# A two-layer graph network: three loads begun at slot 19, and two low parts made on GpSimd

### What does this kernel compute?

```python
h = relu(layernorm(x))
weight = einsum('rb,bio->rio', w_comp, bases)          # 8 bases, 512 x 512
h_rel = einsum('ni,rio->rno', h, weight)
msg = h_rel[etype, src] * edge_weight
x = x + segment_sum(msg, dst) + h_bias

h = relu(layernorm(x))
loops = arange(n); row = concat(src, loops); col = concat(dst, loops)
deg = segment_sum(ones, row); dis = rsqrt(deg)
g = h @ W.T + b
x = x + relu(segment_sum((dis[row] * dis[col])[:, None] * g[row], col))
```

### What was edited?

Four edits. SyncE waits for a new semaphore before it copies x to its DRAM copy `x_base`; TensorE raises it with the first matmul of slot 19 (13 + 6). As the queue goes in order, everything behind it starts later too: the second load of W1, the biases, the first tiles of `x_base`, and the later type rows. The low parts of bases 4 and 6 are made by GpSimd, after it has issued the gathers of slots 34 and 38. For those two, ScalarE scales the f32 base in place and then copies it to the high part, two passes where there was one. Whoever waits for low parts waits for both semaphores. Two semaphores of VectorE's `layer1` become the general link of its chain, which is the same wait.

```diff
+        KEEP_AT = S0[1] + 6
+        POOL_BASES, POOL_AT = (4, 6), (LAST[1] + 10, LAST[1] + 14)
...
+        def low_made(eng, n):
+
+            by_pool = sum(b in POOL_BASES for b in range(n))
+            if n > by_pool:
+                eng.wait_ge(s_blo, n - by_pool)
+            if by_pool:
+                eng.wait_ge(s_blo_pool, by_pool)
...
             load_types(1)
+
+            sp.wait_ge(s_keep, 1)
             sp.dma_start(xbase_d[:, :], x[:, :]).then_inc(s_xbase, 16)
...
             for s in range(SL):
                 gather(s)
+                if s in POOL_AT:
+                    n = POOL_BASES[POOL_AT.index(s)]
+                    pool.wait_ge(s_bhi, n + 1)
+                    g.tensor_tensor(base_hl[:, n, 1, :, :], base_in[:, n + 2, :, :], base_hl[:, n, 0, :, :],
+                                    ALU.subtract).then_inc(s_blo_pool, 1)
...
                 if r == 2:
-                    act.wait_ge(s_blo, NB)
+                    low_made(act, NB)
...
                 if n >= 2:
-                    act.wait_ge(s_blo, n - 1)
+                    low_made(act, n - 1)
+                if n in POOL_BASES:
+
+                    a.activation(base_in[:, n + 2, :, :], base_in[:, n + 2, :, :], ACT.Copy,
+                                 scale=scale[:, SC_BASE:SC_BASE + 1]).then_inc(s_bscaled, 1)
+                    act.wait_ge(s_bscaled, POOL_BASES.index(n) + 1)
+                    a.copy(base_hl[:, n, 0, :, :], base_in[:, n + 2, :, :]).then_inc(s_bhi, 1)
+                    return
...
-                v.tensor_tensor(x1, x1, hb_t[0:r, :], ALU.add).then_inc(s_hb, 1)
-                dve.wait_ge(s_hb, q + 1)
+                link(v.tensor_tensor(x1, x1, hb_t[0:r, :], ALU.add))
...
-                        split_base(k)
+                        if k not in POOL_BASES:
+                            split_base(k)
...
-                        mm(there, gath[:, s % UN, D * t + P * f:D * t + P * (f + 1)], sel_parts[:, here, k, 0:NB * w, u],
-                           start=first and t == 0 and u == 1, stop=True, skip_group_check=True)
+                        last = mm(there, gath[:, s % UN, D * t + P * f:D * t + P * (f + 1)], sel_parts[:, here, k, 0:NB * w, u],
+                                  start=first and t == 0 and u == 1, stop=True, skip_group_check=True)
+                        if s == KEEP_AT and f == n_mm == 0:
+                            last.then_inc(s_keep, 1)
...
-                        pe.wait_ge(s_blo, b + 1)
+                        low_made(pe, b + 1)
```

More of the change, by code:

```diff
@@ L406, in gnn_kernel @@
         s_xbase = sem("s_xbase")
+        s_keep = sem("s_keep")
         s_ohlt = sem("s_ohlt")
@@ L461, in gnn_kernel @@
         s_blo = sem("s_blo")
+        s_blo_pool = sem("s_blo_pool")
         s_wtr = sem("s_wtr")
@@ L465, in gnn_kernel @@
         s_xb = [sem("s_xb0"), sem("s_xb1")]
-        s_hb = sem("s_hb")
         s_x1 = sem("s_x1")
@@ L471, in gnn_kernel @@
         s_sd1 = sem("s_sd1")
-        s_rcp1 = sem("s_rcp1")
+        s_bscaled = sem("s_bscaled")
         s_nmr1 = sem("s_nmr1")
@@ L1210, in _ @@
                 dve.wait_ge(s_any_xi, 1)
-                v.tensor_copy(deg[:, :], any_deg)
+                v.tensor_copy(deg[:, :], any_deg).then_inc(s_keep, 1)
                 for i in range(NT):
@@ L1304, in layer1 @@
                 dve.wait_ge(s_sd1, q + 1)
-                v.reciprocal(rstd[0:r, q:q + 1], rstd[0:r, q:q + 1]).then_inc(s_rcp1, 1)
-                dve.wait_ge(s_rcp1, q + 1)
+                link(v.reciprocal(rstd[0:r, q:q + 1], rstd[0:r, q:q + 1]))
                 v.scalar_tensor_tensor(nmr[0:r, q:q + 1], mv[0:r, q, 0:1], -1.0, rstd[0:r, q:q + 1],
```

### What does the profiler show before the change?

One profiled execution on the slowest core, in us unless ns is written; L12 is line 12 of the kernel. 1 busy time (PEld: TensorE's weight loads), 2 busy tenths in 40 slices (PEclk: granted clock), 3 DMA queues, 4 the chain that ended last, 5 costly groups with the idle time before them and its releaser, 6 DMA issues.

```text
span 615.0 us, 15718 instructions
## 1 busy us (share of the span) xinstructions
PE 499.2 (81%) x5824; PEld 317.1 (52%) x5824; DVE 329.2 (54%) x948; ACT 152.4 (25%) x273; POOL 341.8 (56%) x466
## 2 busy tenths in 40 slices
PE   3032573989899899999999999999897866989996
PEld 1021462656566556656655566556464545545442
DVE  8685668857853356755557446545542221544121
ACT  2590535523320122322212203202210000341021
POOL 3105657777567766757747677677676777200000
PEclk9655765899999999999999999999897997889999
DMA  8879996488777977868958778788788787323043
GB/s 270 269 285 350 388 335 205 133 231 233 221 214 222 269 218 213 271 187 232 280 144 265 225 213 266 218 236 271 213 252 252 218 240 235 98 69 103 2 99 69
DMA packets 50866, 133.98 MB, mean 218 GB/s; under 512 B 10031, under 2 KB 16288, under 8 KB 50726
## 3 DMA queue, kind: packets, MB, share of 16 engines
q0 software_dynamic: 27040, 99.60, 54.3%
q1 hardware_dynamic: 22796, 32.16, 16.5%
q10 hardware_dynamic: 954, 1.13, 0.6%
HBM read 124.32 MB, written 11.10 MB: 220 GB/s over the span
## 4 chain that ended last, share of the span: by engine, by line
PE 53%; DMA 15%; DVE 10%; issue 8%; POOL 8%; ACT 4%; ACTq 1%; DVEq 0%; POOLq 0%
PE PS L1548 22%; PE PS L1528 17%; DMA gath<-rows_layer,srcs 12%; POOL gath L729 7%; PE PS L1625 7%; PE PS L1568 4%; DVE room_b L1246 1%; DMA edge_records<-room_c 1%; DMA w1t<-edge_records,w1t 1%; DVE zt L1246 1%; PE PS L1534 1%; ACT room_b L837 1%; ACT room_b L848 1%; PE PS L1557 1%; DVE room_b L1282 1%
## 5 line engine op out<-in xcount | busy, mean ns | idle before, releaser
L729 POOL DMA_INDIRECT gath<-rows_layer,srcs x335 | 333.6, 996 | 168.6 <-issue 96.7
L1528 PE MATMUL PS<-sel,gath 128*128 128x48 f16 (+7 forms) x4020 | 299.6, 207 | 58.0 <-DMA gath<-rows_layer,srcs 33.9
L1528 PEld LDWEIGHTS PS<-sel,gath 128*128 128x128 f16 x4020 | 233.9, 103 | 172.2 <-issue 95.8
L1548 PE MATMUL PS<-room_b,zt 128*128 128x512 f16 x480 | 167.8, 391 | 0.7 <-DMA gath<-rows_layer,srcs 0.6
L1548 PE MATMUL PS<-room_b 128*128 128x512 f16 (+1 forms) x480 | 152.8, 387 | 1.7 <-DMA gath<-rows_layer,srcs 1.4
L1152 DVE TENSOR_TENSOR masks<-iota_n,dloc 128x24 bf16<-128x24 f32 (+12 forms) x92 | 18.1, 197 | 103.5 <-issue 60.7
L1534 PE MATMUL PS<-oh_ad,gath 128*128 128x30 bf16 (+7 forms) x335 | 65.0, 194 | 0.0
L788 ACT CAST val<-val_f 128x64 f16<-128x64 f32 x42 | 11.0, 261 | 204.1 <-DVE val_f L1116 204.1
L1548 PEld LDWEIGHTS PS<-room_b 128*128 128x128 f16 (+1 forms) x480 | 48.0, 105 | 16.5 <-DMA gath<-rows_layer,srcs 1.9
L1548 PEld LDWEIGHTS PS<-room_b,zt 128*128 128x128 f16 x480 | 45.1, 100 | 7.7 <-issue 1.1
L1158 DVE TENSOR_TENSOR sel<-masks,val 128x192 f32<-128x192 bf16 (+12 forms) x92 | 38.8, 422 | 0.0
(11 more groups left out here) (201 smaller groups left out, 394.4 us busy)
## 6 DMA issues: line engine op xcount, KB each, us to landing
room_b<-in_L_gnn_bases_dram SPq DMA_DIRECT2D x8, 1024.0 KB, 11.2
gath<-rows_layer,srcs POOLq DMA_INDIRECT x335
u_t<-types_by_slot SPq DMA_DIRECT2D x44, 64.0 KB
x_base<-in_x_dram SPq DMA_DIRECT2D x1, 2500.0 KB, 22.4
x_t<-x_base SPq DMA_DIRECT2D x19, 128.0 KB
u_t<-in_x_dram SPq DMA_DIRECT2D x9, 256.0 KB, 6.5
x_layer<-x_t SPq DMA_DIRECT2D x18, 128.0 KB
u_t<-x_layer SPq DMA_DIRECT2D x18, 128.0 KB, 2.7
```

The costliest lines, as they stand in the source:

```text
L729: pool.indirect_dma_start(out=gath[:, s % UN, :], out_offset=None, in_=tab0_d[:, :], in_offset=bass.IndirectOffsetOnAxis(ap=srcs[:, s:s + ...
L1528: mm(there, gath[:, s % UN, D * t + P * f:D * t + P * (f + 1)], sel_parts[:, here, k, 0:NB * w, u], start=first and t == 0 and u == 1, sto ...
L1548: last = mm(PS[0:r, PBANK[q], :], zt[q % 2][:, t, f, b, 0:r], base_hl[:, b, u, f, :], start=(m == 0), stop=(m == NM - 1))
```

### How long did it take before?

| | |
|---|---|
| median of 3 runs | 617.87 us (615.42 to 620.23) |
| the profiled execution | 616.8 us, span 615.0 us |
| PE busy | 499.2 us (81%), granted clock 0.91 on average |
| DVE, ACT, POOL busy | 329.2 us (54%), 152.4 us (25%), 341.8 us (56%) |
| DMA | 133.98 MB, 218 GB/s over the span |
| chain that ended last | PE 53%, DMA 15%, DVE 10%, issue 8%, POOL 8%, ACT 4% |

### What happened to the run time?

Slower: a run takes 0.71% more time than it did.

| | before | after |
|---|---|---|
| median | 616.13 us, 42 runs (612.45 to 620.23) | 620.67 us, 42 runs (616.95 to 627.23) |
| ratio to before, 95% interval | | 1.0071 (1.0057 to 1.0085) |
| span of the profiled execution | 615.0 us | 616.7 us |

The change made the kernel slower by 0.7%. The ratio leaves out two slow runs of the kernel after (627.07 and 627.23 us). The two spans differ by less than the medians, partly because the profiled execution of after began its gathers 1.4 us earlier than that of before (49.89 against 51.32 us), ahead of anything that the change touches. So stages are compared here, from one event to a later one of the same trace.

A forecast was written before the change was run, and what follows sets the result against it. The prediction took full DMA engines to bound 50 to 80 us, gathers slots 34 to 38, and TensorE the rest behind slot 50. 617.9 - 6.5 + 0.5 + 3.5 = 615.4 us; forecast 615 us, 8 in 10 between 607 and 621 us.

The forecast's parts named there:

- The first stretch: 50 to 80 us, DMA engines full: the gather awaited 13.93 us falls to about 7 us, a gain of 6.5 us.
- the copy at its new place: Copy to x_base moved to slot 19, near 85 us, with eight gathers of lead: charged 0.5 us.
- The term: 50 to 80 us: 6.5 us gained on the slow gather, without the x_base copy and second W1 load.
- The second stretch: Slots 34 to 38, where gathers are the chain: GpSimd's subtractions and waits, ScalarE's extra passes, charged 3.5 us in all.
- GpSimd's wait for the scaled base: Slots 34 to 38: GpSimd stops gathering while it waits for the scaled base; no separate size given.
- the upper estimate: Slots 34 to 38: 4.7 us a subtraction on GpSimd, twice VectorE's 2.35 us; 9.4 us for both.
- The 3 us given back: Slots 34 to 38: gathers no longer slowed by VectorE's splits give back about 3 us.
- both shifts: Changes of both stretches carry through to the end, as TensorE is nearly always busy behind slot 50.
- The other side: Subtractions over 5 us, ring dry twice, copy delaying gathers at slots 20 to 30: 621 us; over 1% slower had 0.10.

### Why was the prediction wrong?

The prediction was 615 us, a little faster than before; the kernel became slower by 0.7%, 620.67 against 616.13 us.

**The main cause of the outcome.** The change has two parts, and each was run alone. The late start of the copy of x and of what stands behind it makes the kernel 3.5 us faster (611.98 against 615.49 us). The two bases whose low parts GpSimd makes cost 7.0 us (622.49 us). The second part loses because GpSimd is the engine that issues the gathers, and these are the chain in that stretch: while it subtracts, no gather goes out. The gather of slot 39 goes out 25.5 us after the flush that follows slot 24, where it was 16.5 us before. The two subtractions (4.08 and 5.45 us) add 9.5 us to this, and the wait for ScalarE's second pass over the first of the bases adds 2.5 us; 3.1 us come back, of which 2.1 us because fewer gathers are slowed by VectorE's splits. That leaves 9.0 us. With the gathers of slots 35 and 39 merely held back to nearly these times, and nothing subtracted by GpSimd, the kernel took 619.1 us, 7.1 us more than without the holding.

**The first stretch: right in its cause, too large in size.** The prediction said that the copy fills the DMA engines and that a gather awaited for 13.93 us would come after about 7 us. From this it took a gain of 6.5 us (13.93 less 7 is 6.9), and charged 0.5 us for the copy at its new place. TensorE's wait for gathers in 50 to 80 us did fall by 6 us, from 8.8 to 2.8 us. But with the late start alone the kernel gained only 3.5 us. Behind the removed wait stood others, nearly as late. In the changed kernel TensorE then waited 1.6 us for ScalarE. VectorE ended the codes of all slots, from which its selection matrices are built, at 75.7 us, and ScalarE's part of the first flush, which waits for them, began at once. The next load of type rows landed at 75.7 us too, so that a faster VectorE alone would have met this load. VectorE reached its own part of the flush only at 77.5 us:

```profile
75.22 0.47 DVE L1165 SCALAR_TENSOR_TENSOR code<-zt,b_t 128x312 bf16<-128x312 f32 x1
75.97 0.29 DVE L1130 TENSOR_SCALAR oh_t<-u_t,rel 128x256 bf16<-128x256 bf16 x1 [0.28 <-DVE code L1165]
...
77.46 2.46 DVE L1271 SCALAR_TENSOR_TENSOR zt<-PS,zt 128x512 f16<-128x512 f32 x4
```

That part began 4.5 us earlier than before (at 81.99 us), of which 1.4 us are the earlier start of the whole run, so 3.1 us are left. The term took the full shortening of one wait and did not ask what would end the next one last. The 0.5 us for the copy at its new place did not show: from the flush after slot 24 to the one after slot 48 it is 34.7 us with the late start alone, and 35.6 us before.

**The second stretch: the step that failed.** The prediction charged 3.5 us for GpSimd's new work, and it cost 7.0 us alone. The prediction allowed 4.7 to 9.4 us for the two subtractions and took 3 us off again, which makes 1.7 to 6.4 us; the 3.5 us charged leave 6.5 us for the subtractions. They took 9.5 us, 3.0 us more than that and just above the upper estimate. GpSimd's wait for the scaled base was named and got no number; it was 2.5 us. The 3 us given back were right in size, 3.1 us, although only 2.1 us of them came from the splits. So the gather of slot 39 came 9.0 us late, of which 3.5 us were charged. The ring of eight buffers, which lets gathers run ahead of TensorE, took up only 2.0 us of this: the flush after slot 48 began 19.1 us after that gather before, and 17.1 us after it in the changed kernel. Little more was to be had. In the changed kernel the gather of slot 47 goes out 10.3 us after that of slot 39, takes 4.4 us to land, and the matmuls of slots 47 and 48 take 2.4 us; the shortest distance of any run was 16.95 us, with the gathers held. So 9.0 us less 2.0 us give the 7.0 us.

On the length of such a subtraction, the Trainium skill (GPSIMD Engine Reference, 3.1 Elementwise) gives GpSimd about 2.6 cycles an element for two inputs; at its 1.2 GHz that makes 4.4 us for 2048 elements, an estimate from the page. The trace agrees roughly, with 4.08 us where nothing stood in its way.

**ScalarE's second pass got no number of its own.** The prediction named the two passes and charged nothing that is theirs alone. With the late start, both passes kept and the low parts made by VectorE the kernel took 616.2 us, 4.2 us more than with single passes. VectorE's splits come in order, and the flush after slot 37 waits for the last of them; this flush began 22.6 us after the one after slot 24, and 19.3 us with single passes.

**What carries through: right.** The prediction said that both shifts last to the end as TensorE is nearly always busy. From the flush after slot 62 to the end it is 453.3 us before, 452.6 us after, and 453.6 us with the late start alone.

**The other side.** The strongest way to a slower kernel was put at 621 us, and 620.67 us was measured, but the number is in part luck. That way had subtractions of over 5 us each (they took 4.08 and 5.45 us), and it had the copy at its new place hold up gathers, which did not show. It also started from 617.9 us, the median of three runs, where 42 runs gave 616.1 us. What it had right is that the gathers come too late: TensorE waited 5.8 us for them in 100 to 150 us, and 2.3 us before. In hindsight, with the measured gain of 3.5 us, and for the second stretch the 9.0 us of lateness less the 2.0 us taken up, the sum is 616.1 - 3.5 + 7.0 = 619.6 us.

**What stays open.** With the gathers held to nearly the same times and nothing subtracted by GpSimd, the ratio to before is 1.0058; with the whole change it is 1.0071. The intervals overlap, and whether the 0.8 us between them is VectorE held by GpSimd, the flush that waits for the low part, or the gathers being 0.6 to 0.7 us later still, was not separated. Nor was it tried which of the loads that start later, the copy of x or the load of W1 behind it, frees the gathers in the first stretch.

### What carries over to other kernels?

Before work is moved to an engine that looks idle, ask what that engine feeds: an engine that issues transfers in order stops the stream for the whole length of the new work and for every wait ahead of it, and a ring gives back only the slack between the last gather's landing and its first use. When one long wait is removed, look for the engine that finishes next in that place; here it left 3.5 us of an expected 6.0 us. Run the two halves of a mixed change alone, as here a gain of 0.5% was hidden under a loss of 1.3%.

### What did the runs show of the hardware?

GpSimd and VectorE waited for each other, in both directions. In the changed kernel a VectorE operation of 0.28 us took 4.10 us and a split of 2.35 us took 4.37 us beside a subtraction; and the second subtraction took 5.45 us where the first took 4.08 us, as it began while a split was running:

```profile
110.75 4.37 DVE L1307 SCALAR_TENSOR_TENSOR room_b<-room_b,scale_i 128x2048 f16<-128x2048 f32 x1 [5.59 <-ACT room_b L873]
...
119.09 2.35 DVE L1307 SCALAR_TENSOR_TENSOR room_b<-room_b,scale_i 128x2048 f16<-128x2048 f32 x1 [0.82 <-ACT room_b L873]
121.36 4.10 DVE L1130 TENSOR_SCALAR oh_t<-u_t,rel 128x256 bf16<-128x256 bf16 x1
```

The subtraction that began at 119.92 us ended at 125.37 us, and VectorE's operation begun at 121.36 us ended only with it. The Trainium skill (SBUF — State Buffer, Who interferes with whom) says that the two share a pair of ports, that whoever begins first holds it for the whole instruction, and that issue order decides who waits; the trace agrees, with 4.10 us against 0.28 us one way and 5.45 us against 4.08 us the other.

The issue of a gather is held as well: beside a split it takes 1.9 to 3.0 us instead of 0.95 us. Where VectorE made the two low parts by a plain subtraction, this did the same, and a gather beside one took 2.53 us.
